# Expert up products in plain 32-bit on two 64-row bands instead of a high and a low part

## The edit

The up weights stay one plain 32-bit array and the normalised tokens too. A unit is four calls: for each of gate and value one on partitions 0 to 63 and one on 64 to 127, with 256 columns, into two neighbouring banks. The roundings and subtractions that made the parts are gone (of weights on ScalarE and GpSimd, of tokens on VectorE and ScalarE), and the weights are scaled behind GpSimd's other preparations. The two transposes of a half are copied by ScalarE, of the first half one of the two by VectorE. ScalarE waits for a whole unit where it waited for the gate product. There are four gate buffers instead of three, the router has one 32-bit product for each of four groups of tokens, VectorE takes the shift of the logits from GpSimd, and the second half's normalisation, its turning, the reading of the logits and the turning of the routes stand one or two units earlier.

```diff
...
-UPBUF = 3
+GATES = 4
...
-        up_hi = sb("up_hi", [P, 2 * CH * P], F32R)
-        up_lo = sb("up_lo", [P, 2 * CH * P], F32R)
...
-        parts = sb("parts", [P, W8, 2, N])
-        xf = sb("xf", [P, 2, 2, HC], F32R)
-        router_s = sb("router_s", [P, NE])
-        router_parts = sb("router_parts", [P, 2, NE], F32R)
-        gate = shared_f[:, 0:UPBUF * COLS].rearrange("q (k c) -> q k c", k=UPBUF)
+        xf = sb("xf", [P, COLS])
+        h4_parts = sb("h4_parts", [P, 2, 2, HC], F32R)
+        router_s = sb("router_s", [P, 2 * NE])
+        gate = shared_f[:, 0:GATES * COLS].rearrange("q (k c) -> q k c", k=GATES)
...
-        rest_spread = (shared_f[:, UPBUF * COLS:(UPBUF + 1) * COLS], up_w[:, 4 * COLS:5 * COLS])
-        spread_w = up_w[:, 0:4 * COLS].rearrange("q (k c) -> q k c", k=4)
+        rest_spread = (sb("rest_spread0", [P, COLS]), sb("rest_spread1", [P, COLS]))
+        spread_w = sb("spread_w", [P, 4, COLS])
...
-        TURNED_BANKS = ((1, 4), (3, 7))
-        UP_BANKS = ((2, 6), (1, 3), (0, 5))
-        DOWN_BANKS = (4, 3, 0, 5, 4, 3, 0, 5)
-        REST_SPREAD_BANKS = (0, 5, 2, 6, 1, 3)
+        TURNED_BANKS = ((1, 3), (4, 4))
+        UNIT_BANK = (5, 2, 0) * 7 + (5,)
+        DOWN_BANKS = (4, 3, 0, 1, 4, 3, 0, 1)
+        REST_SPREAD_BANKS = (0, 1, 5, 6, 2, 3)
         LOGITS_BANK = 4
...
+        def up_result(n, v):
+
+            return PS[:, UNIT_BANK[n]:UNIT_BANK[n] + 2, v * HC:(v + 1) * HC]
...
-        HIGH_AFTER = 3
-        PARTS_AT = 6
-        ROUTE_AT = 7
-        ROUTE_TURN = 2 * CH - 1
+        RESIDUAL_AT = 2
+        TURN_AT = 5
+        LOGITS_AT = 6
+        ROUTE_AT = 5
+        ROUTE_TURN = 2 * CH - 2
...
-            def parts_to_features(g):
-                pe.wait_ge(sem("parts_ready"), g + 1)
-                for s in range(2):
-                    for u in (2 * g, 2 * g + 1):
-                        t = tp(PS[:, TURNED_BANKS[s][g], (u % 2) * P:(u % 2 + 1) * P], parts[:, 2 * u + s].rearrange("q l d -> q (l d)"), ident)
-                t.then_inc(sem("parts_turned"), 1)
+            def normed_to_features(g):
+                pe.wait_ge(sem("rms2_normed"), g + 1)
+                for u in (2 * g, 2 * g + 1):
+                    t = tp(PS[:, TURNED_BANKS[g][u % 2], (u % 2) * P:(u % 2 + 1) * P], h5n[:, u * P:(u + 1) * P], ident)
+                t.then_inc(sem("h5_turned"), 1)
...
-                pe.wait_ge(sem("router_made"), 3)
-                for t8 in range(8):
-                    u, s = t8 // 2, t8 % 2
-                    t = mm(PS[:, LOGITS_BANK, t8 * 2 * NE:(t8 + 1) * 2 * NE], xf[:, u // 2, s, (u % 2) * P:(u % 2 + 1) * P],
-                           router_parts[:, :, :].rearrange("q l e -> q (l e)"), start=True, stop=True)
+                pe.wait_ge(sem("router_made"), 1)
+                for u in range(4):
+                    t = mm(PS[:, LOGITS_BANK, u * 2 * NE:(u + 1) * 2 * NE], xf[:, u * P:(u + 1) * P], router_s[:, :],
+                           start=True, stop=True)
                 t.then_inc(sem("logits_mm"), 1)
...
-            pe.wait_ge(sem("up_split"), 3)
-            half_ready(0)
+            pe.wait_ge(sem("up_scaled"), 3)
+            pe.wait_ge(sem("xf_by_vector"), 1)
+            pe.wait_ge(sem("xf_by_scalar"), 1)
+            freed_at = {}
             for n in range(2 * CH):
                 g, ch = n // CH, n % CH
                 if n == 1:
                     output3(1)
                 if n == 2:
                     pe.wait_ge(sem("h45_ready"), 1)
-                if n == PARTS_AT:
+                if n == TURN_AT:
                     pe.wait_ge(sem("h45_ready"), 2)
-                    parts_to_features(1)
-                if n == ROUTE_AT:
-                    half_ready(1)
+                    normed_to_features(1)
+                if n == LOGITS_AT:
+                    pe.wait_ge(sem("xf_by_scalar"), 2)
                     router_products()
                 if n == ROUTE_TURN:
                     routes_to_rows()
-                if n >= UPBUF:
-                    pe.wait_ge(sem("hh_ready"), n - UPBUF + 1)
-                moving = xf[:, g].rearrange("q s c -> q (s c)")
+                banks = (UNIT_BANK[n], UNIT_BANK[n] + 1)
+                if max(freed_at.get(bank, 0) for bank in banks) > 0:
+                    pe.wait_ge(sem("hh_ready"), max(freed_at.get(bank, 0) for bank in banks))
+                if LOGITS_BANK in banks:
+                    pe.wait_ge(sem("logits_read"), 1)
+                for bank in banks:
+                    freed_at[bank] = n + 1
                 for v in range(2):
                     at = (2 * ch + v) * P
-                    up = PS[:, UP_BANKS[n % UPBUF][v], :]
-                    mm(up, up_hi[:, at:at + P], moving, start=True, stop=False)
-                    mm(up, up_lo[:, at:at + P], moving, start=False, stop=True).then_inc(sem("up_mm"), 1)
+                    for s in range(2):
+                        r = slice(HALF * s, HALF * s + HALF)
+                        t = mm(PS[:, UNIT_BANK[n] + s, v * HC:(v + 1) * HC], up_w[r, at:at + P], xf[r, g * HC:(g + 1) * HC],
+                               start=True, stop=True)
+                t.then_inc(sem("up_mm"), 1)
...
-            def up_high(n):
-                piece = slice(UP_PIECES[n], UP_PIECES[n + 1])
-                act.wait_ge(sem("up_scaled"), n + 1)
-                f(up_hi[:, piece], up_w[:, piece], ACT.Copy).then_inc(sem("up_high"), 1)
...
-            def high_part(g):
-
-                act.wait_ge(sem("rms2_normed"), g + 1)
-                f(parts[:, 4 * g:4 * g + 4, 0, :].bitcast(F32R), tiles(h5n)[:, 4 * g:4 * g + 4], ACT.Copy)\
-                    .then_inc(sem("high_ready"), 1)
-
             def turned_copy(g):
-                act.wait_ge(sem("parts_turned"), g + 1)
-                f(xf[:, g, 1, :], PS[:, TURNED_BANKS[1][g], 0:HC], ACT.Copy).then_inc(sem("xf_ready1"), 1)
+
+                act.wait_ge(sem("h5_turned"), g + 1)
+                start = 0 if g else P
+                f(xf[:, g * HC + start:(g + 1) * HC], PS[:, TURNED_BANKS[g][1], start:HC], ACT.Copy).then_inc(sem("xf_by_scalar"), 1)
...
-                act.wait_ge(sem("up_mm"), 2 * n + 1)
-                if n >= UPBUF:
-                    act.wait_ge(sem("hh_ready"), n - UPBUF + 1)
-                f(gate[:, n % UPBUF, :], PS[:, UP_BANKS[n % UPBUF][0], :], ACT.Silu).then_inc(sem("gated"), 1)
+                act.wait_ge(sem("up_mm"), n + 1)
+                if n >= GATES:
+                    act.wait_ge(sem("hh_ready"), n - GATES + 1)
+                f(gate[:, n % GATES, :].rearrange("q (s c) -> q s c", s=2), up_result(n, 0), ACT.Silu).then_inc(sem("gated"), 1)
                 if n == 0:
                     squares3(1)
-                if n == HIGH_AFTER:
-                    high_part(1)
-                if n == PARTS_AT - 1:
+                if n == TURN_AT - 1:
...
-            pool.wait_ge(sem("v2_centred"), 2)
+            pool.wait_ge(sem("up_w_loaded"), 16)
             for n in range(3):
-                piece = slice(UP_PIECES[n], UP_PIECES[n + 1])
-                pool.wait_ge(sem("up_scaled"), n + 1)
-                pool.wait_ge(sem("up_high"), n + 1)
-                g_.tensor_tensor(up_lo[:, piece], up_w[:, piece], up_hi[:, piece].bitcast(F32), ALU.subtract).then_inc(sem("up_split"), 1)
+                piece = up_w[:, UP_PIECES[n]:UP_PIECES[n + 1]]
+                g_.tensor_scalar(piece, piece, a("ln2"), None, ALU.mult).then_inc(sem("up_scaled"), 1)
...
-            pool.wait_ge(routed, 1)
-            pair("shift", "logits", spread("top"), ALU.subtract).then_inc(sem("logits_read"), 1)
...
-            def low_part(g):
-                ts = slice(4 * g, 4 * g + 4)
-                ve.wait_ge(sem("high_ready"), g + 1)
-                v.tensor_tensor(parts[:, ts, 1, :], tiles(h5n)[:, ts], parts[:, ts, 0, :], ALU.subtract)\
-                    .then_inc(sem("parts_ready"), 1)
-
-            def turned_copy(g):
-                ve.wait_ge(sem("parts_turned"), g + 1)
-                v.tensor_copy(xf[:, g, 0, :], PS[:, TURNED_BANKS[0][g], 0:HC]).then_inc(sem("xf_ready0"), 1)
+            def turned_copy():
+                ve.wait_ge(sem("h5_turned"), 1)
+                v.tensor_copy(xf[:, 0:P], PS[:, TURNED_BANKS[0][0], 0:P]).then_inc(sem("xf_by_vector"), 1)
...
-            high_part(0)
             normalised(0)
-            ve.wait_ge(sem("rms2_normed"), 1)
-            low_part(0)
             divide("att3", 7, 1, FH, FHD)
-            turned_copy(0)
+            turned_copy()
...
-                ve.wait_ge(sem("up_mm"), 2 * n + 2)
-                v.tensor_tensor(hh[:, ch, :, g * HC:(g + 1) * HC], PS[:, UP_BANKS[n % UPBUF][1], :].rearrange("q (s c) -> q s c", s=2),
-                                gate[:, n % UPBUF, :].rearrange("q (s c) -> q s c", s=2), ALU.mult).then_inc(sem("hh_ready"), 1)
+                v.tensor_tensor(hh[:, ch, :, g * HC:(g + 1) * HC], up_result(n, 1),
```

(81 more changed lines are left out.)

## The program it belongs to

```python
NE, TOPK, HID = 8, 2, 170
x = x + y @ wo.T
flat = _rmsnorm(x, ln2_w).reshape(-1, Cx)
probs = jax.nn.softmax(flat @ router_w.T, axis=-1)
tp, ti = jax.lax.top_k(probs, TOPK)
tp = tp / (jnp.sum(tp, axis=-1, keepdims=True) + 1e-09)
weights = jnp.sum(tp[..., None] * jax.nn.one_hot(ti, NE, dtype=flat.dtype), axis=1)
out = jnp.zeros_like(flat)
for e in range(NE):
    hh = jax.nn.silu(flat @ w1[e].T) * (flat @ w3[e].T)
    out = out + weights[:, e:e + 1] * (hh @ w2[e].T)
return x + out.reshape(Bx, Tx, Cx)
```

## The kernel as it stood

| | before |
|---|---|
| median of 3 runs | 115.33 us (115.17 to 115.43) |
| span of the profiled execution | 113.6 us |
| time of the profiled execution | not listed apart from the three above |
| TensorE busy (PE) | 100.9 us, 89% |
| VectorE busy (DVE) | 77.6 us, 68% |
| ScalarE busy (ACT) | 66.9 us, 59% |
| GpSimd busy (POOL) | 47.7 us, 42% |

### Profiler output for the unedited kernel

How to read it: one execution, slowest core, us unless ns; L and a number is a source line. 1 busy time by engine, 2 the same in 40 slices (tenths; PEclk the granted TensorE clock), 3 DMA queues, 4 the chain that set the end, 5 groups by cost and what they waited for, 6 DMA issues and landing times.

```text
span 113.6 us, 2205 instructions
## 1 busy us (share of the span) xinstructions
PE 100.9 (89%) x824; PEld 64.7 (57%) x827; DVE 77.6 (68%) x169; ACT 66.9 (59%) x128; POOL 47.7 (42%) x75
## 2 busy tenths in 40 slices
PE   5998987999999999988879888899999999999810
PEld 2344546466767746464559665687888775324400
DVE  0001526597988445595679974589589999999981
ACT  5003653986686954946488558467476667577140
POOL 7500016899998499004352073030012350827300
PEclk9999999999999999999999999999999999999996
DMA  3999994000000000000000000000000000000004
GB/s 107 382 378 419 434 417 189 0 0 0 0 6 0 3 0 3 6 0 0 0 3 6 0 0 6 0 0 0 0 0 6 0 0 0 0 3 0 0 0 92
DMA packets 2826, 6.99 MB, mean 61 GB/s; under 512 B 1280, under 2 KB 1408, under 8 KB 2688
## 3 DMA queue, kind: packets, MB, share of 16 engines
q1 hardware_dynamic: 2272, 6.72, 15.3%
q10 hardware_dynamic: 544, 0.13, 0.5%
HBM read 6.59 MB, written 0.26 MB: 60 GB/s over the span
## 4 chain that ended last, share of the span: by engine, by line
PE 73%; DVE 11%; ACT 9%; issue 3%; POOL 1%; ACTq 0%; DVEq 0%; POOLq 0%
PE PS L717 9%; PE PS L718 9%; PE PS L725 7%; PE PS L399 5%; PE PS L332 4%; PE PS L410 4%; PE PS L366 4%; PE PS L314 4%; PE PS L584 3%; PE PS L356 3%; PE PS L424 3%; PE PS L733 2%; ACT shared_f L818 2%; DVE shifted L1276 1%; PE PS L381 1%
## 5 line engine op out<-in xcount | busy, mean ns | idle before, releaser
L717 PE MATMUL PS<-xf,up_hi 128*128 128x512 f32 x44 | 17.8, 405 | 0.2 <-DVE xf L1433 0.2
L718 PE MATMUL PS<-xf,up_lo 128*128 128x512 f32 x44 | 17.3, 394 | 0.0
L1485 DVE TENSOR_TENSOR shared_h<-PS,shared_f 128x512 f32<-128x512 f32 x22 | 15.0, 683 | 3.4 <-ACT shared_f L997 3.1
L997 ACT ACTIVATE shared_f<-PS 128x512 f32<-128x512 f32 x22 | 13.1, 596 | 6.4 <-PE PS L718 6.3
L804 ACT ACT_TABLE_LOAD x9 | 11.5, 1283 | 0.9 <-PEq L1702 0.7
L1274 DVE TENSOR_REDUCE top<-PS 128x8 f32<-128x512 f32 x12 | 8.3, 688 | 2.2 <-PE PS L399 1.9
L717 PEld LDWEIGHTS PS<-xf,up_hi 128*128 128x128 f32 x44 | 8.3, 188 | 2.2 <-issue 0.4
L718 PEld LDWEIGHTS PS<-xf,up_lo 128*128 128x128 f32 x44 | 8.3, 188 | 1.8
L1276 DVE TENSOR_TENSOR shifted<-PS,top 128x512 f32<-128x512 f32 x12 | 8.3, 691 | 0.4
L1095 POOL TENSOR_SCALAR up_w<-up_w,pack_a_sb 128x896 f32<-128x896 f32 (+1 forms) x3 | 8.0, 2671 | 0.0
L725 PE MATMUL PS<-shared_h,down_w 128*64 128x512 f32 x32 | 7.8, 605 | 0.0
(11 more groups left out here) (208 smaller groups left out, 214.2 us busy)
## 6 DMA issues: line engine op xcount, KB each, us to landing
shared_x<-x_dram SPq DMA_DIRECT2D x3, 512.0 KB, 7.1
up_w<-pack_d_dram SPq DMA_DIRECT2D x1, 1408.0 KB, 11.3
shared_x<-x_dram SPq DMA_DIRECT2D x2, 576.0 KB, 4.1
pack_c_sb<-pack_c_dram SPq DMA_DIRECT2D x1, 796.5 KB, 12.8
shared_x<-x_last_dram SPq DMA_DIRECT2D x2, 288.0 KB, 5.5
pack_b_sb<-pack_b_dram SPq DMA_DIRECT2D x1, 455.0 KB, 8.5
down_w<-pack_e_dram SPq DMA_DIRECT2D x1, 352.0 KB, 13.0
pack_a_sb<-pack_a_dram SPq DMA_DIRECT2D x1, 162.0 KB, 5.5
```

What stands on the lines that cost most here:

```text
L717: mm(up, up_hi[:, at:at + P], moving, start=True, stop=False)
L718: mm(up, up_lo[:, at:at + P], moving, start=False, stop=True).then_inc(sem("up_mm"), 1)
L997: f(gate[:, n % UPBUF, :], PS[:, UP_BANKS[n % UPBUF][0], :], ACT.Silu).then_inc(sem("gated"), 1)
L1485: v.tensor_tensor(hh[:, ch, :, g * HC:(g + 1) * HC], PS[:, UP_BANKS[n % UPBUF][1], :].rearrange("q (s c) -> q s c", s=2), gate[:, n % UPBU ...
```

## Measured

The edit hardly moved the run time (+0.41%).

| | before | after |
|---|---|---|
| median | 115.38 us (17 runs) | 115.86 us (17 runs) |
| ratio after/before | | 1.0041 (1.0022 to 1.006) |
| span of the profiled execution | 113.6 us | 114.4 us (its time 116.23 us) |
| TensorE, VectorE, ScalarE, GpSimd busy | 100.9, 77.6, 66.9, 47.7 us | 101.9, 76.0, 63.9, 40.6 us |

The changed kernel is 0.4% slower, although VectorE, ScalarE and GpSimd do less. First the page of the changed kernel: slices in tenths, then the groups of the units (L721 the up products and their weight loads, L1444 VectorE's product, L989 Silu).

A forecast was written before the change was run, and what follows sets the result against it. TensorE was taken to set the pace in the 22 up units, busy 22.98 of 23.00 us. Savings of 0.7 in the units, 0.3 for turns and logits and 0.8 ahead made 1.8 us off: 113.5 us, range 112.3 to 115.8.

The forecast's parts named there:

- An unbroken unit takes 0.86 to 0.9 us: Up units on TensorE: four plain 32-bit calls on two 64-row bands take 0.86 to 0.9 us, against 0.93 before.
- The 0.2 us start comes once per group, hidden in an unbroken stream: Banded products on TensorE: four more records cost 0.43 to 0.46 us; the rest, about 0.2, is a start once per group.
- the breaks to be 0.3 us cheaper: Between the up units: two of the four turns and the split sum of logits go, about 0.3 us off.
- 0.90 us per unit on average, as Silu starts late and VectorE is nearly as slow: In the 22 up units: the gain can't all be taken, VectorE needing some 0.85 us per unit; 0.7 us off.
- 0.8 us off ahead of the units: Before the first up product: VectorE's rounding and subtraction and half of the 0.66 us turning go, copies shrink; 0.8 us off.
- The work on high and low parts of the weights on GpSimd and ScalarE was in the shadow: Preparation of up_hi and up_lo on GpSimd and ScalarE: hidden behind other engines, so removing it gains nothing.
- The strongest way to the other side: every unit pays the start, 117.3 us: Up units at 1.07 us each: 3.1 us more, less 1.1, gives 117.3 us; chance of slower 0.16.

## Afterwards

### Why the prediction was wrong

The prediction was 1.8 us less, 113.5 us, in a range of 112.3 to 115.8. Measured is 0.5 us more, 115.86 against 115.38 us.

**The main cause.** TensorE's up products now run on two 64-row bands, while four pieces of work between them (an output product, a turn, the router products, the turning of the routes) still use all 128 rows. Each change of the division of the rows costs TensorE time. An extra small product on all rows put between steady units cost 0.61 us each in the changed kernel and 0.22 us each in the kernel before; made on two bands, it cost 0.22 us in the changed kernel as well. So 0.39 us is lost for each excursion of this product, out and back. The kernel's own four breaks became 0.39, 0.30, 0.30 and 0.31 us dearer by the Silu starts, 1.3 us together (0.84, 0.74, 1.20 and 0.79 us after, 0.45, 0.44, 0.90 and 0.48 before). The records show what is lost: where the division changes, the first weight load starts only with its own product, 0.31 us behind the start of the last pair of records; where it stays, the load starts while the product ahead still runs, and the next record comes 0.22 us behind the last. With three of the four made on bands too, the changed kernel took 114.68 us against 115.19 of the kernel before on the same chip, ratio 0.9953 (0.9928 to 0.9978): with most of the cause taken away, the change is a small gain. (Some 0.1 us of that comes from the transposes, which are shorter on bands.) The Trainium skill, on the page TensorEngine Tiling (Array Packing), section Key Properties, says "Mode switching requires drain: Changing tiling mode (not just tile) drains the TensorE". The three kernels with the extra product agree, and put the price at 0.39 us for a pair of switches.

**The second cause, in part argued.** Silu started behind a unit's two gate products before, and starts behind the whole unit now. With only this edit the kernel before took 116.47 us against 115.19, ratio 1.0096 (1.0063 to 1.0129). In the changed kernel TensorE waits for free banks about 0.9 us in all between units 12 and 19, and 0.63 us at the end, until 96.22 us, for VectorE's product of the last unit but one. That these waits come from the late start isn't shown: no run gave the changed kernel the early start back, and in the kernel before, with the late start alone, the wait at the end was only 0.16 us (96.28 to 96.44). The units of the changed kernel are also faster (two take 1.72 us in place of 1.87), and VectorE has its router steps among the units there, which leaves less time for a pair of banks to come free.

Step by step:

- *An unbroken unit takes 0.86 to 0.9 us.* Right: 0.86 us in a row, from 0.93 before. Two banded groups of four and eight records in the old trace gave it.
- *The 0.2 us start comes once per group, hidden in an unbroken stream.* Right in itself, and the clue that was not followed: this 0.2 us was half of the price of going to bands and back. The stream is broken four times, and the prediction never counted by how often. It even took the breaks to be 0.3 us cheaper, for having less to do; they were 1.3 us dearer. This is the step that failed. The smaller work was real (two transposes fewer, where four took 0.44 us), and the switches cost more than it gave.
- *0.90 us per unit on average, as Silu starts late and VectorE is nearly as slow.* The wait was foreseen, its size at the edge: 0.04 for 22 units is 0.9 us, and that much is seen between units 12 and 19. But the end of the units was left out, where TensorE waits another 0.63 us.
- *0.8 us off ahead of the units.* Right, a little short: from the first step on the normalised tokens to the first up product it was 2.50 us before and is 1.47 now, 1.03 us gained.
- *The work on high and low parts of the weights on GpSimd and ScalarE was in the shadow.* Right: from 9 to 70 us the two traces run alongside, 0.39 us apart, though GpSimd is busy for 7.1 us less.
- *The strongest way to the other side: every unit pays the start, 117.3 us.* Right about what would be paid, wrong about when: not at each unit, but at each return from all rows to bands, and at each way out. (It took 1.07 us for such a unit; the row that it points to has 1.09, with which its sum gives about 117.8 us.)

The units' stretch adds up: 22 x 0.07 us is 1.5 off, 1.3 more for the breaks, 0.9 for the waits between units 12 and 19 and 0.6 for the wait at the end, which is 1.3 us more, as measured. What each of the two waits would be without the other wasn't separated: a fourth pair of banks let TensorE stream up to unit 19, but by its own wait for the bank of the routes it held TensorE idle for 0.7 us at their turning, and its ratio of 1.0026 (0.9995 to 1.0058) can't be told from 1.0041 (1.0022 to 1.006).

### What to carry to other kernels

When products move to row bands, count how often the stream goes to products on all rows and back, and cut those pieces into the same bands, even at twice as many instructions: here sixteen banded router records took 0.79 us and eight on all rows 0.99. If a short group of banded records in a trace is longer by a constant than its columns ask for, look at what stands ahead of and behind it. And a consumer that waits for the whole of a unit lengthens the way round the ring of buffers by the part that it waits for. Here that cost most where VectorE had other steps to do among its products, and a sum of the plain durations didn't show it.

### What was not expected of the hardware

The switch costs on both sides: of the 0.39 us, about 0.2 us are in the unit behind the break (1.06 us against 0.86), the rest is in the break itself (the extra product on all rows took 0.42 us from its start to that of the next unit, the banded one 0.22). By the starts of the single records it is four times about 0.1 us: ahead of the first record on all rows, behind it, ahead of the first pair on bands, and behind that pair. The four breaks of the kernel became 0.39, 0.30, 0.30 and 0.31 us dearer, although they hold different work; the turn isn't a clean case, as it lost two transposes and has a wait. Starting Silu 0.47 us later in the kernel before, in a loop whose ring had slack by the plain sum of its durations (an estimate of 1.6 us from the end of a unit until its banks are free, against 1.87 us for two units), cost 1.1 us in all.
